# DLRM tower on one core: the third tile's h1 transposes placed among the last tile's products, and the last tile's layers taken by halves of columns

### What is the reference?

```python
e = jnp.stack([tbl_0[ids[:, 0]], ..., tbl_25[ids[:, 25]]], axis=1)   # 512 x 26 x 128
T = jnp.concatenate([dense[:, None, :], e], axis=1)
Z = jnp.einsum('bnd,bmd->bnm', T, T)
z = Z[:, iu0, iu1]                          # 351 pairs, upper triangle
h = jnp.concatenate([z, r_dense], axis=1)
h = jnp.maximum(h @ W_top1 + b_top1, 0.0)   # 479 -> 512
h = jnp.maximum(h @ W_top2 + b_top2, 0.0)   # 512 -> 256
y = h @ W_top3                              # 256 -> 1
```

### What was edited?

Three things move; no product, transpose or copy is added or dropped. The transposes of the third tile's h1 (and the copies behind them) move from between the last tile's feature transposes to between the last tile's second and third job of products, as it is for the other tiles. The two products that put layer two's bias into the last tile's PSUM bank move from behind the dense part of layer one to ahead of the transposes of the pairs. In the last tile the second part of layer one and all of layer two are worked half by half (for each half: high part, then low part) and not kind by kind (high part of both halves, then low part of both); the three transposes of the earlier tiles' y move from ahead of the h1 transposes to between their two halves.

```diff
--- before.py
+++ after.py
@@ -269,7 +269,7 @@
                 more = t + 1 < T
                 product(t, 0)
                 product(t, 1)
-                if 0 < t and more:
+                if t > 0:
                     turn_h1(t - 1)
                 if more:
                     turn(t + 1, 0)
@@ -288,9 +288,7 @@
                     turn_within(t + 1, 4)
                 l1(t)
                 if t == T - 2:
-                    turn(t + 1, 3)
-                    turn_h1(t)
-                    for g in range(4, len(slots_of(t + 1))):
+                    for g in range(3, len(slots_of(t + 1))):
                         turn(t + 1, g)
             turn_h1(T - 1)
             l2(T - 1)
@@ -507,14 +505,13 @@
                 if t == T - 1:
                     for who in range(2):
                         pe.wait_ge(products_taken[who], (t + 1) * JOBS - 1)
+                    bias()
                     turn_pairs(t, 0)
                 for n, part in enumerate(h1_parts(t)):
                     for x, w in ((dense_hi, w1d_hi), (dense_hi, w1d_lo), (dense_lo, w1d_hi)):
                         pe.matmul(ps_h1_of(t, n), x[:], w[:, h1_cols(part)], start=(x is dense_hi and w is w1d_hi), stop=False)
                 if t < T - 1:
                     turn_pairs(t, 0)
-                else:
-                    bias()
 
             def turn_pairs(t, n):
                 part = z_parts(t)[n]
@@ -531,28 +528,32 @@
                 parts = [(ps_h1_of(t, n), h1_cols(part)) for n, part in enumerate(h1_parts(t))]
                 if t == 0:
                     pe.wait_ge(w1_lo_ready, 2)
+                kinds = ((z_hi_ready, z_hi, (w1z_hi, w1z_lo)), (z_lo_ready, z_lo, (w1z_hi,)))
                 for n, part in enumerate(z_parts(t)):
-                    for ready, z, weights in ((z_hi_ready, z_hi, (w1z_hi, w1z_lo)), (z_lo_ready, z_lo, (w1z_hi,))):
+
+                    order = ([(kind, half) for kind in kinds for half in range(len(parts))] if n == 0 else
+                             [(kind, half) for half in range(len(parts)) for kind in kinds])
+                    for (ready, z, weights), half in order:
+                        into, cols = parts[half]
                         pe.wait_ge(ready, t + n + 1)
-                        for into, cols in parts:
-                            for j in range(part.start, part.stop):
-                                for w in weights:
-                                    last = pe.matmul(into, z[0:chunk_rows(j), j, :], w[0:chunk_rows(j), j, cols],
-                                                     start=False, stop=(z is z_lo and j == CH - 1))
-                            if z is z_lo and part.stop == CH:
-                                last.then_inc(l1_done, 1)
-                        if t == T - 1 and n == 0 and z is z_hi:
+                        for j in range(part.start, part.stop):
+                            for w in weights:
+                                last = pe.matmul(into, z[0:chunk_rows(j), j, :], w[0:chunk_rows(j), j, cols],
+                                                 start=False, stop=(z is z_lo and j == CH - 1))
+                        if z is z_lo and part.stop == CH:
+                            last.then_inc(l1_done, 1)
+                        if t == T - 1 and n == 0 and z is z_hi and half == 1:
                             turn_pairs(t, 1)
                         if t < T - 2 and z is z_hi:
                             turn(t + 1, 4)
 
             def turn_h1(t):
-                if t == T - 1:
-                    pe.wait_ge(y_ready, t)
-                    for n in range(t):
-                        last = pe.transpose(ps_g[0:1, 2, n * P:(n + 1) * P], y[:, n:n + 1], ident[:])
-                    last.then_inc(y_turned, 1)
                 for n, part in enumerate(h1_parts(t)):
+                    if n == 1:
+                        pe.wait_ge(y_ready, t)
+                        for i in range(t):
+                            last = pe.transpose(ps_g[0:1, 2, i * P:(i + 1) * P], y[:, i:i + 1], ident[:])
+                        last.then_inc(y_turned, 1)
                     pe.wait_ge(h1_ready, t + n + 1)
                     wait_ring(pe, "h1", t, n)
                     for c in range(part.start, part.stop):
@@ -565,8 +566,8 @@
                     pe.wait_ge(w2_lo_ready, 1)
                 elif t < T - 1:
                     pe.wait_ge(h2_sum, t)
-                for ready, part_of_h1t, weights in ((h1t_hi_ready, h1t_hi, (w2_hi, w2_lo)), (h1t_lo_ready, h1t_lo, (w2_hi,))):
-                    for n, part in enumerate(h1_parts(t)):
+                for n, part in enumerate(h1_parts(t)):
+                    for ready, part_of_h1t, weights in ((h1t_hi_ready, h1t_hi, (w2_hi, w2_lo)), (h1t_lo_ready, h1t_lo, (w2_hi,))):
                         pe.wait_ge(ready, t + n + 1)
                         for c in range(part.start, part.stop):
                             for w in weights:
```

### What does the profiler show before the change?

The page is one execution under the profiler, slowest core; times in us unless marked ns, Lnnn a source line. Parts: engine busy times, 40 slices in busy tenths (PEclk is TensorE's granted clock), DMA queues, the critical chain, the costliest instruction groups (busy, mean ns, idle before and its releaser), DMA issues.

```text
span 124.1 us, 2043 instructions
## 1 busy us (share of the span) xinstructions
PE 115.0 (93%) x703; PEld 95.6 (77%) x703; DVE 86.3 (70%) x207; ACT 70.3 (57%) x120; POOL 78.0 (63%) x78
## 2 busy tenths in 40 slices
PE   6999987999999999979998999999999797999992
PEld 6966554667888887769977799968999466997970
DVE  5395959999999999948985367871477714467321
ACT  4176347688999998954751747243382512354150
POOL 6578788788888978888878787777777720000000
DMA  3889999995897898942212221212212110000000
GB/s 73 268 209 257 219 216 240 226 262 149 231 271 209 197 177 319 361 143 63 63 42 63 48 55 50 55 50 53 61 49 57 42 42 5 0 0 0 0 5 1
DMA packets 7380, 15.00 MB, mean 121 GB/s; under 512 B 1869, under 2 KB 3527, under 8 KB 7370
## 3 DMA queue, kind: packets, MB, share of 16 engines
q1 hardware_dynamic: 5114, 10.28, 31.3%
q0 software_dynamic: 2112, 4.33, 14.1%
q10 hardware_dynamic: 144, 0.26, 0.6%
HBM read 14.86 MB, written 0.00 MB: 120 GB/s over the span
## 4 chain that ended last, share of the span: by engine, by line
PE 59%; DVE 18%; DMA 9%; SPq 4%; ACT 4%; issue 3%; ACTq 0%; DVEq 0%
PE ps_g L494 24%; PE ps_g L463 12%; DVE onehot L628 10%; DMA ids_bc<-ids_by_table 9%; PE ps_h L540 9%; DVE table_lo L636 5%; PE ps_t L477 4%; PE ps_h L573 2%; PE ps_t L527 2%; SPq L357 2%; PE ps_t L560 2%; SPq L355 1%; ACT z_hi L820 1%; PE ps_h L513 1%; PE ps_g L573 1%
## 5 line engine op out<-in xcount | busy, mean ns | idle before, releaser
L404 POOL DMA_INDIRECT rows<-tbl,ids_sb x66 | 75.3, 1141 | 21.0 <-issue 19.8
L628 DVE TENSOR_SCALAR onehot<-ids_bc,row_ids 125x512 fp32r<-125x512 int32 (+1 forms) x78 | 33.4, 470 | 5.0 <-DMA ids_bc<-ids_by_table 5.0
L463 PE MATMUL ps_g<-onehot,table_hi 125*128 125x512 f32 (+1 forms) x88 | 33.4, 394 | 1.1 <-DVE onehot L628 0.9
L463 PE MATMUL ps_g<-onehot,table_lo 125*128 125x512 f32 (+1 forms) x88 | 33.5, 401 | 0.5 <-DVE table_lo L636 0.3
L494 PE MATMUL ps_g<-feat 128*128 128x104 f32 x256 | 30.3, 275 | 1.6 <-ACT feat L413 0.8
L494 PEld LDWEIGHTS ps_g<-feat 128*128 128x128 f32 x256 | 29.4, 192 | 2.6 <-ACT feat L413 1.7
L463 PEld LDWEIGHTS ps_g<-onehot,table_lo 125*128 125x128 f32 x88 | 16.5, 188 | 8.3 <-DVE table_lo L636 5.2
L431 DVE COPY gram<-ps_g 27x208 f32<-27x208 f32 (+1 forms) x34 | 12.3, 363 | 12.9 <-PE ps_g L494 12.3
L463 PEld LDWEIGHTS ps_g<-onehot,table_hi 125*128 125x128 f32 x88 | 16.5, 190 | 5.0 <-issue 1.7
L431 ACT COPY gram<-ps_g 27x208 f32<-27x208 f32 (+1 forms) x34 | 10.7, 314 | 16.2 <-PE ps_g L494 16.0
L413 ACT COPY feat<-ps_t 128x512 f32<-128x512 f32 (+2 forms) x14 | 13.2, 943 | 8.3 <-PE ps_t L477 8.2
(11 more groups left out here) (92 smaller groups left out, 114.6 us busy)
## 6 DMA issues: line engine op xcount, KB each, us to landing
table<-tbl SPq DMA_DIRECT2D x6, 448.0 KB
ids_bc<-ids_by_table SPq DMA_DIRECT2D x8, 256.0 KB, 5.5
table<-tbl SPq DMA_DIRECT2D x3, 560.0 KB
rows<-tbl,ids_sb POOLq DMA_INDIRECT x66, 2.7
w1z_sb<-w1z SPq DMA_DIRECT2D x2, 512.0 KB, 7.6
w_sb<-w SPq DMA_DIRECT2D x1, 512.0 KB, 9.5
table<-tbl SPq DMA_DIRECT2D x6, 52.0 KB
table<-tbl SPq DMA_DIRECT2D x1, 280.0 KB
```

Source lines behind the costliest of these rows:

```text
L404: pool.indirect_dma_start(out=rows[:, t % 2, s, :], out_offset=None, in_=(gathered_tables + picked_tables[-1:])[s - 1], in_offset=bass.Ind ...
L463: mm = pe.matmul(ps_g[:, k % 4, b:B], (table_hi, table_lo)[part][0:n, k % TABLES, i * D:(i + 1) * D], onehot[0:n, chunk(k, i) % RING, b:B] ...
L628: dve.tensor_scalar(onehot[0:n, chunk(k, i) % RING, b:B], ids_bc[0:n, k % RAW, b:B], row_ids[c][0:n, i:i + 1], None, ALU.is_equal).then_in ...
```

### How fast was the old version?

| | |
|---|---|
| time, median of 3 runs | 125.53 us (125.41 to 127.06) |
| the profiled execution's own time | 125.89 us |
| its span in the profile | 124.1 us |
| TensorE (PE) busy | 115.0 us, 93% |
| VectorE (DVE) busy | 86.3 us, 70% |
| ScalarE (ACT) busy | 70.3 us, 57% |
| GpSimd (POOL) busy | 78.0 us, 63% |

### What happened to the run time?

New time over old: 0.9898, so faster.

| | before | after |
|---|---|---|
| time, median | 125.68 us (125.41 to 127.06, 4 runs) | 124.46 us (123.68 to 124.76, 4 runs) |
| ratio, 95% interval | | 0.9898 (0.9851 to 0.9946) |
| span of the profiled execution | 124.1 us | 123.0 us |

A forecast was written before the change was run, and what follows sets the result against it. One chain of TensorE work, with short stops on ScalarE and VectorE, was taken to set the time from the last tile's features to the end. The terms, -0.85 + 0.44 - 0.35 - 0.45 = -1.2 us, gave 124.3 us (123.5 to 125.2 in 8 of 10 cases).

The forecast's parts named there:

- The last tile's products begin earlier: Start of the last tile's 64 products: without h1 work ahead of the last feature copy, they begin 0.85 us earlier.
- The h1 transposes among the products cost 0.44 us, and the copies behind them fit: Last tile's products: four h1 transposes add 0.44 us, copies fit beside the third job; products end about 0.4 us earlier.
- The bias products leave the chain: Between dense products and layer one: two bias products, 0.43 us, move mostly into a wait for the packing; 0.35 us gained.
- Layers one and two by halves: Last tile: h1's first half finishes 0.48 us earlier, layer two begins on it while the second is turned; about 0.45 us.
- The way to slower: Last tile: h1's copies hold up product banks, bias delays pairs in full, halves give nothing; 126.4 us.
- The chances: Whole kernel: faster by over 2% with chance 0.05, within 2% 0.92, slower by over 2% 0.03.

### Why was the prediction right, and where its steps were off?

The forecast was 124.3 us, 1.2 us less than before; measured was 124.46 us, 1.2 us less by the medians, ratio 0.9898 (0.9851 to 0.9946). The time came down because two waits of TensorE and one piece of its work were taken off the chain of the last tile: a wait for the last features, the wait between layer one and the first transposes of h1 (in which the transposes of y had stood), and the bias products. Each was shown by putting back that part alone; behind a mark that lies ahead of the change (ScalarE's z_hi copy of the third tile), the end came 0.52 us later with the h1 transposes put back, 0.49 us later with the bias products put back, 0.50 us later with layer one kind by kind, and 0.07 us later with layer two kind by kind. From this mark to the end the whole change took off 1.45 us (24.48 to 23.03), 0.24 us more than the sum forecast. The four parts add up to 1.58 us, as the orders of the two layers are not independent: with layer one alone put back to kind by kind, layer two by halves takes 2.64 us to the end, more than the 2.59 us of the kernel before.

One trace was taken of each kernel, but the traces repeat one another. The last tile's products began 5.51 to 5.53 us behind the mark in the four traces that have the h1 transposes among them, 6.44 and 6.45 in the two that don't. From the first pair transpose to layer one's first load it took 0.89 to 0.90 us with the bias ahead, 1.47 and 1.48 with it behind; from the second z_hi's first product to layer two 2.47 to 2.48 us with layer one by halves, 2.97 in the two with layer one by kind.

- *The last tile's products begin earlier, forecast 0.85 us.* They began 0.93 us earlier. ScalarE no longer has the third tile's h1 copy (0.59 us) ahead of the last group's features, and VectorE's feature copy became the last to arrive, as forecast; 0.30 us of issue lay behind it, not the 0.35 us assumed.
- *The h1 transposes among the products cost 0.44 us, and the copies behind them fit.* The transposes took 0.44 us there. Behind the products the gain was 0.51 us, so 0.42 us of 0.93 was given back, and the copies of h1 on ScalarE and VectorE delayed nothing in the end. They fit with little to spare: VectorE's copies of the next products started 0.33 us behind ScalarE's (109.97 against 109.64) and then ran without a pause until the pairs' packing at 112.01. The forecast for both steps was 0.41 us net; the h1 transposes put back cost 0.52 us at the end.
- *The bias products leave the chain, forecast 0.35 us.* Their place was read rightly, their size was not: the move was worth 0.49 us. The term was taken from the busy times in the chain, 0.31 + 0.12 us. With the bias behind the dense products, the starts from the last dense product to layer one's first stand at 114.83, 115.04, 115.26 and 115.46: 0.63 us instead of one usual step of 0.12 us, and layer one's second product follows 0.23 us later, where it follows 0.13 us later in the changed kernel. The chain had put the rest on the product behind them: there layer one's first four took 0.68 us before and 0.49 us after. Ahead of the transposes the bias costs only 0.08 us, since TensorE there waits for the packed pairs anyway (0.28 us with the bias behind).
- *Layers one and two by halves, forecast 0.45 us.* Layer two of the last tile began 0.49 us earlier for it and then took 0.06 us longer to the end (2.59 us before, 2.65 us after), so 0.43 us in all. The cause is layer one alone: its first half ends four products earlier, and its activation runs beside the second half's products. Put back to kind by kind, layer one brought back the wait ahead of the first h1 transposes: their load started 0.69 us behind layer one's last two products, as in the kernel before, against 0.22 us by halves. The step's other reason, that layer two can start on the first half while the second is being turned, added almost nothing; with layer two kind by kind, it began at the same time and the end came 0.07 us later. That order too begins with the first half's high part, and the second half's was there 0.05 us ahead of its first product.
- *The way to slower,* with the copies of h1 holding up the products and the bias delaying the pairs in full, gave 126.4 us. The products' 0.42 us and the transposes' 0.08 us show that neither happened. The sum was also 0.43 us too high: bias products that delay the pairs in full have still left their old place, so that the move would be a wash, and this way would come to 125.53 + 0.44 = 126.0 us.

The chances, 0.92 for within 2%, fit: all that the change can take off lies behind the mark, and it was 1.45 us. That the median came within 0.2 us of the forecast is in part luck: two of the four terms were too small, by 0.08 and some 0.15 us, the gain from the mark on was 1.45 us and not the 1.2 us that the medians show, and the mark itself lay anywhere from 96.84 to 98.98 us in the six traces.

### To carry to other kernels

Read what moving an instruction is worth from the starts of its neighbours in the timeline, not from its own busy time in the chain: the two bias products showed 0.43 us and gave back 0.49 us net of a new cost. Where a matmul result of several parts is followed by another engine, order the products so that one part is finished early, and its activation hides under the rest; the order of the consumer mattered seven times less here (0.07 us against 0.50). Work that only a later stage needs belongs where the engines behind it have slack, even if it takes its full 0.44 us on the bounding engine, when it stands otherwise in front of a copy that everything waits for.

### What was not expected?

- Around the two bias products, which have a one-row weight (1x128), four starts in a row come late where they stand behind the dense products: the first bias product 0.21 us behind the full one ahead, the second 0.22 us behind that, layer one's first 0.20 us later and its second another 0.23 us later, where full products of the same 256 columns stand 0.12 us apart. The Trainium skill, TensorEngine Tiling (Array Packing), Key Properties, says that changing the tiling mode drains TensorE. A drain would fit the steps into and out of the bias products, if a one-row weight is such a change; the step between the two bias products, both of one row, is 0.22 us as well, so it isn't the whole of it. The last step is seen without a one-row weight as well: behind a plain wait for the second z_hi, the changed kernel's first full product started at 116.00 and its second at 116.23. No run here settles the cause.
- GpSimd's gathers can come late enough to bound the third tile. The mark ahead of the change lay at 97.77 us in the kernel before and at 98.10 us in the changed one, with layer two put back alone at 96.84 us and with the bias products put back alone at 98.98 us, though up to there all do the same work in the same order. Only in the two latest had TensorE waited for gathered rows; the line of the waits of the changed kernel (engine, tile and line, what it waited for, us in total, times, longest):

```profile
PE ps_t L475 <- DMA rows<-tbl,ids_sb: 0.5, 1, 0.5
```

With the bias products put back alone this wait was 2.1 us in two pieces; the other four traces have no such line. By engine, the changed kernel's chain that ended last runs back through the gathers, 57% of its span, where that of the kernel before ran through TensorE, 59%:

```profile
POOL 57%; PE 18%; issue 15%; DMA 5%; DVE 1%; POOLq 1%; ACT 1%; DVEq 0%; ACTq 0%
```

In the groups of instructions, GpSimd's 66 gathers were busy for 76.5 us in the changed kernel:

```profile
L402 POOL DMA_INDIRECT rows<-tbl,ids_sb x66 | 76.5, 1159 | 20.7 <-issue 19.5
```

and for 73.2 us in the one with the early mark:

```profile
L402 POOL DMA_INDIRECT rows<-tbl,ids_sb x66 | 73.2, 1109 | 20.9 <-issue 19.5
```

Why one execution's gathers take longer than another's is not shown. The marks of the changed kernel and the early one differ by 1.26 us, almost as much as the gain of 1.45 us, so two spans alone would have told little; counting from the mark made the parts readable.
